# One chunk's transposed rows in other row buffers and loaded during the last scores, VectorE's statistics ahead of its mixing, and r over a value bank

## The edit

`lnT0` moves behind `xrT0`, so that it lies over `ln1b` and `xa`, and `diff`, `xkT0` and `xrT0` lie over K and `ln1T`. The first `lnT` load waits for the last first-normalisation rows and their transposes, and no longer for the last scores; `differences(0)` waits for the scores. In the last chunk VectorE takes six `mix` ahead of `l2_rows`, and the others behind `attn_stats` of each tile in lots of 3, 4 and 3. At the start of the FFN half the last `ln2_stats` comes ahead of `differences(1)`. `ps_r` takes the banks of `ps_o0` and the first `ps_v` those below it; the wait for `s_l2` goes from the first r to the first value product.

```diff
-            lnT = [sb(bctx, "lnT0", [128, 8, LPAD + 512], BF16)]
             diff = sb(bctx, "diff", [128, 8, 512], BF16)
             xkT = [sb(bctx, "xkT0", [128, 8, 512], BF16)]
             xrT = [sb(bctx, "xrT0", [128, 8, 512], BF16)]
+            lnT = [sb(bctx, "lnT0", [128, 8, LPAD + 512], BF16)]
...
+            ps_v = [ps(bctx, "ps_v0", [128, 1024], F32)]
             ps_r = ps(bctx, "ps_r", [128, 1024], F32)
-            ps_v = [ps(bctx, f"ps_v{i}", [128, 1024], F32) for i in range(2)]
+            ps_v.append(ps(bctx, "ps_v1", [128, 1024], F32))
...
                 if c + 1 == NCH:
-                    sp.wait_ge(p_s, NSB * NCH)
+                    sp.wait_ge(s_n1, NTALL)
+                    sp.wait_ge(s_l1T[0], 16 * ln1T_upto(NTALL - 1, 0))
+                    sp.wait_ge(s_l1T[1], 16 * ln1T_upto(NTALL - 1, 1))
                     ln2_all_stored(BASE[-1] - 1)
                     load_lnT(0)
...
                 if c == 0:
-                    pe.wait_ge(s_l2, NCH)
                     pe.wait_ge(s_yat, NTALL)
...
                     if u == 0:
+                        pe.wait_ge(s_l2, NCH)
...
                 if c > 0:
                     dve.wait_ge(s_mix, 16 * c)
+                else:
+                    dve.wait_ge(p_s, NSB * NCH)
...
                     if c == NCH - 1 and w == 0:
                         differences(0)
-                    if c == NCH - 1:
-                        for m in range(4 * w, 4 * w + 4):
+                        for m in range(6):
+                            mix(0, m)
+                    if w == 0:
+                        l2_rows(c)
+                    if c == NCH - 1 and w >= 1:
+                        for m in range((6, 9, 13)[w - 1], (9, 13, 16)[w - 1]):
                             mix(0, m)
                     if w >= 1:
                         ln2_stats(c, w - 1)
-                    if w == 0:
-                        l2_rows(c)
...
+                if c == 0:
+                    ln2_stats(NCH - 1, NT[-1] - 1)
                 if more:
                     differences(c + 1)
-                    for m in range(2 if c == 0 else 9):
-                        mix(c + 1, m)
-                if c == 0:
-                    ln2_stats(NCH - 1, NT[-1] - 1)
-                    for m in range(2, 9):
+                    for m in range(5 if c == 0 else 9):
                         mix(c + 1, m)
                 for t in range(3):
                     gate(4 * c + t)
                     if more:
-                        for m in range((9, 11, 13)[t], (11, 13, 16)[t]):
+                        for m in range((5, 9, 13)[t] if c == 0 else (9, 11, 13)[t],
+                                       (9, 13, 16)[t] if c == 0 else (11, 13, 16)[t]):
                             mix(c + 1, m)
```

## The computation

```python
def attn(x, K, V):                      # K, V: [4096, 1024]
    g = gelu(x @ K.T, approximate=False)
    w = g / norm(g, axis=-1) * sqrt(4096)
    return w @ V

def ffn(x, W_r, W_k, W_v, mu_r, mu_k):  # W: [1024, 1024]
    x_prev = shift_down_by_one_row(x)   # zeros ahead of each sequence
    xr = mu_r * x + (1 - mu_r) * x_prev
    xk = mu_k * x + (1 - mu_k) * x_prev
    r = sigmoid(xr @ W_r.T)
    return r * (square(relu(xk @ W_k.T)) @ W_v.T)

x = x + layernorm(attn(layernorm(x), K, V))   # x: [4, 8192, 1024] float32
x = x + layernorm(ffn(layernorm(x), ...))
```

## Baseline

| what | before |
|---|---|
| median of 3 runs | 1348.95 us (1340.13 to 1353.2) |
| the profiled execution | 1338.67 us |
| its span, slowest core | 1337.6 us (cores 1327.3 to 1337.6) |
| PE busy | 1243.5 us (93%) |
| DVE busy | 923.3 us (69%) |
| ACT busy | 424.0 us (32%) |
| POOL busy | 170.5 us (13%) |
| PE busy, 27th and 28th of 40 slices | 9 and 7, then 3 in the 29th (tenths) |

### Profiler output for the unedited kernel

The page is one execution under the profiler, slowest core; times in us unless marked ns, Lnnn a source line. Parts: engine busy times, 40 slices in busy tenths (PEclk is TensorE's granted clock), DMA queues, the critical chain, the costliest instruction groups (busy, mean ns, idle before and its releaser), DMA issues.

```text
span 1337.6 us, 20165 instructions; the slowest of 8 cores (1327.3 to 1337.6 us)
## 1 busy us (share of the span) xinstructions
PE 1243.5 (93%) x6050; PEld 588.5 (44%) x6050; DVE 923.3 (69%) x2230; ACT 424.0 (32%) x584; POOL 170.5 (13%) x94
## 2 busy tenths in 40 slices
PE   0699999999999999999999999997399999999996
PEld 0244454464554644444444444443143444444442
DVE  2476587487686877876875876780668778777745
ACT  1332242242322423323322422330133444434442
POOL 2000100100101001011001001100021122221122
PEclk9999999999999999999999999999699999999998
DMA  9997322212214133033123203109345454244231
GB/s 173 197 176 150 91 88 72 99 44 79 111 15 127 49 95 110 9 95 118 40 68 100 86 25 118 72 15 170 84 113 165 123 131 145 108 128 127 95 127 63
DMA packets 95451, 133.99 MB, mean 100 GB/s; under 512 B 67552, under 2 KB 67552, under 8 KB 92528
## 3 DMA queue, kind: packets, MB, share of 16 engines
q1 hardware_dynamic: 92176, 109.64, 27.5%
q0 software_dynamic: 3168, 23.07, 10.3%
HBM read 97.53 MB, written 42.21 MB: 104 GB/s over the span
## 4 chain that ended last, share of the span: by engine, by line
PE 87%; DMA 6%; DVE 4%; issue 1%; ACT 1%; DVEq 0%; another core or an unknown queue 0%; POOL 0%; SPq 0%; ACTq 0%; POOLq 0%
PE ps_s L352 33%; PE ps_o L396 30%; PE ps_r L428 8%; PE ps_v L442 8%; PE ps_k L412 7%; DMA lnT<-ln2d 4%; DMA xa<-xin 2%; DVE xrT L682 1%; DVE xkT L682 1%; DVE diff L664 0%; DVE st L583 0%; DVE st L582 0%; DVEq L555 0%; POOL x1b L321 0%
## 5 line engine op out<-in xcount | busy, mean ns | idle before, releaser
L396 PE MATMUL ps_o<-V_sb,gT 128*128 128x512 bf16 x2112 | 462.6, 381 | 33.6 <-ACT yb L474 30.8
L352 PE MATMUL ps_s<-ln1T,K_sb 128*128 128x512 bf16 (+2 forms) x2304 | 445.8, 356 | 1.4 <-ACT ln1T L463 1.4
L396 PEld LDWEIGHTS ps_o<-V_sb,gT 128*128 128x128 bf16 x2112 | 206.7, 98 | 283.4 <-issue 39.2
L352 PEld LDWEIGHTS ps_s<-ln1T,K_sb 128*128 128x128 bf16 x2304 | 225.7, 98 | 220.3 <-issue 3.5
L496 ACT ACTIVATE gT<-ps_s 128x512 bf16<-128x512 f32 (+2 forms) x288 | 158.3, 550 | 271.8 <-PE ps_s L352 271.7
L631 DVE TENSOR_TENSOR tmp<-gT 128x512 f32<-128x512 bf16 (+2 forms) x279 | 188.1, 676 | 53.7 <-ACT gT L496 34.1
L306 POOL TENSOR_TENSOR yb<-yb,xr 128x1024 f32<-128x1024 f32 x33 | 79.2, 2399 | 863.0 <-ACT yb L474 863.0
L639 DVE TENSOR_TENSOR acc<-acc,tmp 128x512 f32<-128x512 f32 (+2 forms) x279 | 177.0, 634 | 0.9
L428 PE MATMUL ps_r<-Wr_sb,xrT 128*128 128x512 bf16 x512 | 117.4, 383 | 3.0 <-ACT tb L542 3.0
L442 PE MATMUL ps_v<-Wv_sb,kaT 128*128 128x512 bf16 x512 | 115.7, 379 | 0.0
L412 PE MATMUL ps_k<-xkT,Wk_sb 128*128 128x512 bf16 x512 | 112.0, 379 | 1.2 <-ACT rl L523 1.2
(11 more groups left out here) (68 smaller groups left out, 622.3 us busy)
## 6 DMA issues: line engine op xcount, KB each, us to landing
xa<-xin SPq DMA_DIRECT2D x32, 512.0 KB, 5.0
xr<-xin SPq DMA_DIRECT2D x32, 512.0 KB, 4.3
x1s<-yb SPq DMA_DIRECT2D x32, 512.0 KB, 2.9
x1b<-x1s SPq DMA_DIRECT2D x32, 512.0 KB, 3.4
out<-x1b SPq DMA_DIRECT2D x32, 512.0 KB, 2.7
ln2d<-ln2b SPq DMA_DIRECT2D x33, 256.0 KB, 2.1
K_sb<-kT POOLq DMA_DIRECT2D x8, 1024.0 KB, 37.8
V_sb<-vv POOLq DMA_DIRECT2D x8, 1024.0 KB, 89.6
```

The costliest lines, as they stand in the source:

```text
L352: i = pe.matmul(ps_s[use % 3][:, 0:COLS[c]], K_sb[:, o + d * 512:o + d * 512 + 128], ln1T[:, d * 512:d * 512 + COLS[c]], start=(d == 0), s ...
L396: i_ = pe.matmul(ps_o[n % 2][:, h * 512:(h + 1) * 512], gT[:, s * 512 + o:s * 512 + o + 128], V_sb[:, s * D + h * 512:s * D + (h + 1) * 51 ...
```

## On the chip

New time over old: 0.9694, so faster.

The changed kernel takes 1306.3 us (median of 4 runs, 1304.13 to 1306.94). Its ratio to the kernel before is 0.9694, with a 95% interval of 0.9642 to 0.9746. The span of the slowest core in the profiled execution goes from 1337.6 to 1303.1 us, that is, by 34.5 us.

The account below looks back on a forecast made before the run. The prediction took TensorE to bound the kernel. The 30.8 us pause, about 2.6 us of its clock, and most of 3.0, 1.2 and 1.6 us from late VectorE sum to 34 to 39 us; likeliest 1308 us, range 1294 to 1322 us.

Parts of the forecast that it names:

- The term of 30.8 us: Last attention chunk: TensorE's one 30.8 us wait for a scaled tile goes, as VectorE has its data at 898.6 us.
- One step of its working: VectorE before the first tile's statistics: data at 898.6 us, differences and six mixes about 9 us, free by about 912 us.
- The clock that the prediction added to this term, 2.6 us: After the pause: clock of 0.50 over 3 us and 0.79 over 5 us, about 2.6 us lost, comes back.
- The term of 5.8 us: FFN half: waits of 3.0 us before r, 1.2 before k and 1.6 of clock, from late VectorE, should mostly go.
- The step that failed: FFN half: with the last `ln2_stats` early, the first chunk's mixes are done before k and r of the second.
- The sum: Whole kernel: the pause, its clock loss and the waits and clock laid to late VectorE make 34 to 39 us.
- the likeliest time: Whole kernel: 1308 us, range 1294 to 1322 us; chance 0.93 of faster by over 1%.
- The banks: Move of r over a value bank: gives nothing of its own, since r waited for the last scaled tile before too.
- The danger that was named: Last tiles' row loads take 47 us each, hold statistics some 20 us, clock 0.50 for 40 us more: about 1350 us.

## Afterwards

### Why the prediction was right, and which of its terms was not

**The main cause.** In the kernel before, the first transposed load of the FFN half was issued together with 6.3 MB of weights, and took 47 us instead of 6.4. VectorE, which takes its instructions in order, had its work on that load ahead of the statistics of the last attention tiles, so TensorE stood still for 30.8 us before the third product of the last attention chunk, which needs the buffer of the first. The change gains because the load is issued some 27 us before the weights, at 871.6 us, and has landed when VectorE comes to it. With the early load alone, the kernel before went to 1300.62 us (ratio 0.9656); with everything but the early load, nothing was gained (ratio 1.0057, 1.001 to 1.0103).

**Both halves of the mechanism were needed for the wait.** With the load left at its late place but the weights held back until it had landed, it was there in under 7 us and the kernel took 1301.6 us: the 47 us were the weights. The Trainium skill (DMA: Bandwidth & Descriptors, "Queues, rings and completion order") says that each DMA engine goes round the queues that have work, a packet at a time. That fits a load and weights that end within a few us of each other (945.8 and about 941 us in the kernel before); no trace here shows the turns themselves. With the load late and slow but the statistics taken ahead of it, the wait at the product buffer was gone on all cores, and the kernel took 1312.72 to 1326.77 us (ratio 0.9812); in the traced execution the load took 53.5 to 66.1 us on three cores, and the first product of the FFN half waited for it.

**The term of 30.8 us** came out as forecast: the wait is gone, and the differences, six mixes, statistics and later mixes fit in the products of 13.8 us. One step of its working does not add up as written: data at 898.6 us and 9 us of differences and mixes do not make 912 us. The trace shows why it did no harm: VectorE is busy with the squares of the scores until about 902.6 us, and the differences and six mixes then run from 902.6 to 909.3 us. The clock that the prediction added to this term, 2.6 us, came back too: the granted clock was 0.50 and 0.79 in the 8 us after the pause before, and is 1.00 in the same place now.

**The term of 5.8 us was mis-sized.** The prediction gave 3.0 us before r, 1.2 us before k and 1.6 us of clock between 1000 and 1040 us to a late VectorE, and said that they should mostly go. Both waits stood in the first chunk of the FFN half, and both went. But a wait of 3.7 us came before k of the second chunk, where the kernel before had none, and behind it the clock fell again. Windows of the kernel after (length; busy us and instructions of PE, PEld, DVE, ACT, POOL; clock, DMA share, GB/s):

```profile
950.00:960.00 10.00, 10.00 (x48) 4.55 (x47) 4.83 (x21) 3.77 (x6) 0.00 (x0) 1.00 0.56 114
960.00:965.00 5.00, 5.00 (x25) 2.29 (x24) 0.83 (x2) 4.15 (x8) 2.36 (x1) 1.00 0.94 226
...
1000.00:1005.00 5.00, 2.53 (x9) 1.07 (x10) 4.60 (x8) 2.73 (x4) 2.72 (x1) 0.87 0.01 3
1005.00:1010.00 5.00, 5.00 (x20) 2.04 (x19) 4.02 (x14) 3.19 (x5) 0.00 (x0) 0.79 0.52 203
```

A clock of 0.87 and of 0.79 over 5 us each loses 0.65 + 1.05 = 1.7 us, as much as the 1.6 us of before. The account is then 30.8 + 3.0 + 1.2 − 3.7 + 2.6 + (1.6 − 1.7) = 33.8 us, against 34.1 us by which the last product begins earlier.

The step that failed was that it would be enough for the first chunk's mixes to be done before k and r of the second. They were; late was what stands behind them. A gate is VectorE's product of r and the value rows (`zb`) with its statistics, and three of them stand between the lots of mixes. VectorE's and ScalarE's timelines of the changed kernel:

```profile
990.05 4.83 DVE L689 SCALAR_TENSOR_TENSOR xrT<-diff,mur_sb,lnT 128x512 bf16<-128x512 bf16 x4
...
994.81 1.21 DVE L699 SCALAR_TENSOR_TENSOR zb<-tb,ps_v 128x1024 f32<-128x1024 f32 x1
...
1000.61 1.24 ACT L519 ACTIVATE zb<-zb,sto 128x1024 f32<-128x1024 f32 x1 [7.59 <-DVE sto L583]
1001.75 1.06 ACT L528 ACTIVATE rl<-ps_k 128x512 f32<-128x512 f32 x2
```

Four mixes stand ahead of the third gate; ScalarE's third row waits for that gate's statistics, and the relu that frees the k buffer stands behind that row in ScalarE's own order. With the old order at the start of the FFN half (lots of two mixes, and the last statistics later) and all else changed, the wait before k went on every core and the kernel took 1303.65 us, against 1309.71 us on the same chip for a kernel with the new order and the old banks. So the new order at the start of the FFN half costs some 5 to 6 us: 6.1 us as measured, 3.7 of wait and 1.7 of clock in the trace. That run put the whole order back at once; that it is the lots, and not the place of the last statistics, rests on the timelines.

**The sum and the likeliest time.** The sum of 34 to 39 us fits the two traced executions, whose spans are 34.5 us apart. The medians are 42.7 us apart, 1348.95 and 1306.3 us. Taken off the median before, the sum gives 1310 to 1315 us; taken off the traced execution's 1338.67 us, it gives 1300 to 1305 us. The prediction doesn't say how it came to 1308 us, so it is partly luck that this lies within 2 us of the measured time. What the sum doesn't hold is the spread: the kernel before went from 1340.13 to 1353.2 us, the kernel after only from 1304.13 to 1306.94. With everything but the early load, one core's load took 64.7 us and made that core 15 us slower than the next. That the slower executions of the kernel before are of this kind is likely, but not shown, for none of them was traced.

**The banks** were forecast to be worth nothing, and no worth shows: with them put back TensorE has the same one wait of 3.7 us on every core (five cores of the changed kernel have 0.2 us more), and the ratio is 0.9703 against 0.9694.

**The danger that was named** was that row loads beside the weights take as long as the transposed load had, and hold VectorE's statistics up. They took 16.6 us, and the stores 12.5. VectorE waited 2.38 and 5.92 us for GpSimd's sums of the last two tiles, but each of GpSimd's 33 adds waited last for ScalarE's scaled tile and none for its rows, and TensorE didn't wait at all.

### What to carry to other kernels

When a small load that the next step needs is issued at the same moment as large loads that are needed later, issue the small one first, or hold the large ones back until it has landed: either was worth about the same here (1300.6 and 1301.6 us), and holding back took one line. When an engine that works in order has something ahead that waits for a DMA, look at what stands behind it, for the wait is passed on to everyone who needs that. And lots of filler work between the steps of a pipeline delay the next engine in order as well; size them by what stands behind the gate.

### What the runs showed of the hardware that was not expected

**The late load was at times slower on single cores, with DMA engines that moved little.** Windows of core 7 in the run of the kernel before with VectorE's statistics ahead of the late load (length; busy us and instructions of PE, PEld, DVE, ACT, POOL; clock, DMA share, GB/s):

```profile
912.00:920.00 8.00, 8.00 (x38) 3.62 (x37) 3.05 (x11) 1.21 (x1) 1.73 (x1) 1.00 0.06 13
...
945.00:965.00 20.00, 8.85 (x42) 3.82 (x39) 0.20 (x1) 0.00 (x0) 0.00 (x0) 0.83 1.11 187
```

The same 8 us on core 3 of that run:

```profile
912.00:920.00 8.00, 8.00 (x39) 3.62 (x38) 3.16 (x12) 1.20 (x1) 0.56 (x1) 1.00 1.02 159
```

After the load and the weights began together, core 7 moved 13 GB/s here and core 3 159. In the run with everything but the early load, core 5 moved 18 GB/s in the same 8 us; its load took 64.7 us, and its long wait was 49.9 us where the other cores had 24.4 to 33.9. What held these cores up is open; no run was made for it.

**A slow load also holds the engine that issues it.** SyncE and then ScalarE on the same core 7:

```profile
898.58 64.02 SPq L223 DMA_TRANSPOSE lnT<-ln2d  x1
962.69 0.52 SPq L193 DMA_DIRECT2D x1s<-yb  x1
```

```profile
966.37 1.21 ACT L474 ACTIVATE yb<-ps_o,stp 128x1024 f32<-128x1024 f32 x1 [26.34 <-DMA x1s<-yb]
```

The instruction that issues the load lasted 64.02 us here, and 4.33 us in the kernel after. The store of the first tile's rows stood behind it on SyncE, and ScalarE waited 26.34 us for that store. So taking the statistics ahead of a slow load doesn't free everything: what the same engine issues behind the load waits too.

**A mix is stretched when GpSimd adds rows.** The kernel after, VectorE and then GpSimd:

```profile
918.27 2.88 DVE L689 SCALAR_TENSOR_TENSOR xrT<-diff,mur_sb,lnT 128x512 bf16<-128x512 bf16 x1
```

```profile
918.26 2.35 POOL L311 TENSOR_TENSOR yb<-yb,xr 128x1024 f32<-128x1024 f32 x1 [16.09 <-ACT yb L479]
```

The instruction took 2.88 us where its median is 0.74, beginning with a GpSimd add of 2.35 us. The Trainium skill (SBUF — State Buffer, "SBUF: two separate sides") states that a VectorE instruction with two SBUF inputs and a GpSimd instruction that reads SBUF share a port pair, which the first to start holds to its end. The trace agrees: 0.74 + 2.35 = 3.09 us is about the 2.88 that the mix took. Four mixes beside an add took 4.83 us, and four without one 2.74 us in the run with the weights held back.
